# A selective scan on VectorE taken in pairs of tiles, with a new interleaving of all lanes

**Trace summary.** The page is one execution under the profiler, slowest core; times in us unless marked ns, Lnnn a source line. Parts: engine busy times, 40 slices in busy tenths (PEclk is TensorE's granted clock), DMA queues, the critical chain, the costliest instruction groups (busy, mean ns, idle before and its releaser), DMA issues.

```text
span 872.5 us, 8611 instructions; the slowest of 8 cores (854.0 to 872.5 us)
## 1 busy us (share of the span) xinstructions
PE 760.1 (87%) x2718; PEld 322.8 (37%) x2718; DVE 634.8 (73%) x1028; ACT 458.9 (53%) x747; POOL 392.4 (45%) x353
## 2 busy tenths in 40 slices
PE   5988888989889798897998999989869878877797
PEld 2534234322344343232543543324424323323344
DVE  4477046247868788897678999977976799999643
ACT  2011722699743376876445598764448655544141
POOL 4541010033983322855742438563553385567202
PEclk9898997998999997998997989977999799999999
DMA  6050320143124734243137142332324234434000
GB/s 157 1 102 25 49 32 2 24 100 99 61 84 113 161 69 79 53 143 99 59 99 134 31 104 91 112 99 63 95 71 82 65 101 116 119 97 123 19 1 18
DMA packets 36645, 68.73 MB, mean 79 GB/s; under 512 B 3088, under 2 KB 5776, under 8 KB 36472
## 3 DMA queue, kind: packets, MB, share of 16 engines
q1 hardware_dynamic: 36600, 68.19, 31.3%
HBM read 60.43 MB, written 7.60 MB: 78 GB/s over the span
## 4 chain that ended last, share of the span: by engine, by line
PE 39%; DVE 31%; ACT 12%; DMA 6%; issue 6%; POOL 5%; SPq 1%; DVEq 0%; POOLq 0%; ACTq 0%
DVE h L1629 13%; DVE bb L1621 6%; PE yb L1692 6%; PE yb L1678 4%; PE w L537 4%; PE v L905 3%; DVE P L730 3%; DMA Q<-q_parts 3%; DMA q_parts<-P 2%; ACT P L664 2%; PE w L592 2%; PE v L928 2%; PE w L564 2%; ACT dA L1610 2%; POOL hc L1647 2%
## 5 line engine op out<-in xcount | busy, mean ns | idle before, releaser
L1647 POOL TENSOR_TENSOR hc<-h,cx 128x512 f32<-128x512 f32 x192 | 237.2, 1238 | 255.0 <-DVE h L1629 230.5
L1692 PE MATMUL yb<-hc,w_early 128*128 128x512 f32 x384 | 211.4, 652 | 15.6 <-POOL hc L1647 11.4
L1610 ACT ACTIVATE dA<-dt_first,neg_a 128x512 f32<-128x512 f32 x128 | 91.3, 723 | 81.7 <-DVE h L1629 80.9
L1629 DVE TENSOR_TENSOR_SCAN h<-dA,bb 128x512 f32<-128x512 f32 x96 | 116.7, 1216 | 16.0 <-ACT dA L1610 9.2
L1629 DVE TENSOR_TENSOR_SCAN h<-dA,h,bb 128x512 f32<-128x512 f32 x96 | 122.3, 1274 | 7.8 <-ACT dA L1610 2.4
L1678 PE MATMUL yb<-zero 128*128 128x512 bf16 x443 | 113.9, 397 | 6.8 <-DMA w_early<-in_early 6.8
L1621 DVE TENSOR_TENSOR bb<-bb,dtu_first 128x512 f32<-128x512 f32 x128 | 87.2, 681 | 26.5 <-PE bb L1598 22.4
L1692 PEld LDWEIGHTS yb<-hc,w_early 128*128 128x128 f32 x384 | 71.4, 202 | 86.3 <-POOL hc L1647 43.7
L1598 PE MATMUL bb<-bcs,sel 128*128 128x512 bf16 x192 | 75.2, 402 | 22.4 <-DVE h L1629 21.7
L1610 ACT ACTIVATE dA<-dt,neg_a 128x512 f32<-128x512 f32 x64 | 45.9, 720 | 44.1 <-DVE h L1629 44.0
L1678 PEld LDWEIGHTS yb<-zero 128*128 128x128 bf16 x443 | 44.7, 103 | 64.0 <-issue 17.9
(11 more groups left out here) (426 smaller groups left out, 1185.2 us busy)
## 6 DMA issues: line engine op xcount, KB each, us to landing
cx<-c_rows SPq DMA_DIRECT2D x192, 256.0 KB
Q<-q_parts SPq DMA_DIRECT2D x24, 192.0 KB, 5.3
c_rows<-low SPq DMA_DIRECT2D x8, 256.0 KB, 4.5
q_parts<-P SPq DMA_DIRECT2D x9, 192.0 KB, 2.6
xin<-in_x SPq DMA_DIRECT2D x4, 384.0 KB, 7.2
out<-xres SPq DMA_DIRECT2D x4, 384.0 KB, 3.0
w_late<-in_late SPq DMA_DIRECT2D x1, 1513.5 KB, 10.6
K<-k_parts SPq DMA_DIRECT2D x24, 48.0 KB, 5.5
```

What stands on the lines that cost most here:

```text
L1610: nc.scalar.activation(dA[n % DBUF][:, :], dt[p][i2][:, columns(half)], ACT.Exp, scale=neg_a[:, k:k + 1]).then_inc(sc.act.done(f"decay{n}" ...
L1629: nc.vector.tensor_tensor_scan(state_window(n), dA[n % DBUF][:, :], product, carried(n) if half else 0.0, op0=ALU.mult, op1=ALU.add).then_ ...
L1647: nc.gpsimd.tensor_tensor(hc[n % HCBUF][:, :], state_window(n), cx[n % CBUF][:, :], ALU.mult).then_inc(sc.pool.done(f"hc{n}"), 1)
L1692: nc.tensor.matmul(yb[:, :], ident, hc[n % HCBUF][:, :], start=n in GROUP_START, stop=n in GROUP_END).then_inc(ys.pe.done(f"sum{n}"), 1)
```

**Starting point.**

| what | value |
|---|---|
| time, median of 3 runs | 872.47 us (871.35 to 874.37) |
| span of the profiled execution, slowest core | 872.5 us |
| spans of the 8 cores | 854.0 to 872.5 us |
| TensorE busy | 760.1 us (87%) |
| VectorE busy | 634.8 us (73%) |
| ScalarE busy | 458.9 us (53%) |
| GpSimd busy | 392.4 us (45%) |
| chain that ended last | PE 39%, DVE 31%, ACT 12%, DMA 6%, issue 6%, POOL 5% |

**Computes.**

```python
dt = softplus(dt @ dt_proj_w.T + dt_proj_b)
A = -exp(A_log)
def step(h, inp):
    dt_t, B_t, C_t, u_t = inp
    dA = exp(dt_t[..., None] * A)
    h = dA * h + (dt_t * u_t)[..., None] * B_t[:, None, :]
    y = einsum('bdn,bn->bd', h, C_t)
    return (h, y)
...
x = x + L0(gn(x)); x = x + L1(gn(x)); x = x + L2(gn(x)); x = x + L3(gn(x))
```

**Modification.** VectorE's steps of the scan go from product 0, scan 0, product 1, scan 1 to product 0, product 1, scan 0, scan 1, and so on for each pair of tiles. The waits of each step stay as they were. The order strings of all five engines are replaced. Each lane has as many steps on each engine as before (on VectorE 384 of lane C among 982), but TensorE has 598 products of zeros (K) where it had 443, so 1645 letters and not 1490.

```diff
-SCAN_DVE = [f"{what}{n}" for n in range(SLOTS) for what in ("in", "h")]
+SCAN_STEPS = [(what, m) for n in range(0, SLOTS, 2) for what in ("in", "h") for m in (n, n + 1)]
+SCAN_DVE = [f"{what}{n}" for what, n in SCAN_STEPS]
...
 ORDER = {
     "pe": (
-        "KKKKKKKKKKKKFFVKKKKKKKKFFFFFVFFFFKKKKKKKKVKKKKKKKKKKKKKKKKKKKKKKKKKKKKFFKKKKKKKKKKKKKKKKKKKKKKKKKKFFKKKKKKKKKKFFFFFKKA"
...
+        "KKKKKKFKKFVKKKKKKKKKKKKFFVFFFFFFFKKFFKKKKKKKKKKKKKKKKKKKKKKKKKKKKKFKKFVKKKKKKKKKKKAAAAFAAAKAKAKAKAFAAAFAAFAAAKAFAFAAAFFF"
...
-        "AABCCYYYACYCKYCCYAACAABFCYYBBFVVBBKVVCCYYFFFFFFFFFVVBCCYVVVVBCVYYVFBCCYYFFFFFFFFFVBCCYYVBYVVBCYBBVVBBCVVKKYCYCBBVVAAVVVA"
...
+        "YCKAAAAKKKKKKFBCBFCYYVVYBBYFCFVCVFYFYFCFFCFVVYCVVCBYVBFVCBVCFVYYFCFCFFFFFCFCFYVYVCYYVVBCYBYBBVYVVBYBCAACBVAYAYAVAVCVAVAV"
...
         def scan_dve(dve, s, p):
 
-            for n, (i2, half, k) in enumerate(TILES):
+            for what, n in SCAN_STEPS:
+                i2, half, k = TILES[n]
                 product = bb[:, columns(n % 2)]
-                if n in GROUP_START:
-                    dve.wait_ge(md.pool.sem, md.pool.number(s, f"dtu{2 * i2 + half}"))
-                dve.wait_ge(sc.pe.sem, sc.pe.number(s, f"b{n}"))
-                nc.vector.tensor_tensor(product, product, dtu[p][i2][:, columns(half)], ALU.mult).then_inc(sc.dve.done(f"in{n}"), 1)
-                yield
+                if what == "in":
+                    if n in GROUP_START:
+                        dve.wait_ge(md.pool.sem, md.pool.number(s, f"dtu{2 * i2 + half}"))
+                    dve.wait_ge(sc.pe.sem, sc.pe.number(s, f"b{n}"))
+                    nc.vector.tensor_tensor(product, product, dtu[p][i2][:, columns(half)], ALU.mult).then_inc(sc.dve.done(f"in{n}"), 1)
+                    yield
+                    continue
                 dve.wait_ge(sc.act.sem, sc.act.number(s, f"decay{n}"))
```

More of the change, by code:

```diff
@@ L189 @@
     "pe": (
[L190 to L193, removed]
@@ L194 @@
-        "CYCFFFFFFFFFVVCCYYVVVVCYYVCYCVFCYYYFFFFFFFFFVCCYYYVCVVYKKKKKKCKKKKKVVYCVVYCKKYCYCVVVVVAAVVAAVVAAVVAAVVAAVCAVAVCACYYAAYYC"
-        "AAVVVAAVVCAVACYYAAYCAYBBAAVCVYCYACAYCAYCAKKKKCYYKKAKKKAACAKKKCAYACKAACAYCABBAYCAAYAYCABBYAYCAABBAYCAKYACKAACAYYCBAYCABCY"
-        "AABCCYYYACYCKYCCYAACAABFCYYBBFVVBBKVVCCYYFFFFFFFFFVVBCCYVVVVBCVYYVFBCCYYFFFFFFFFFVBCCYYVBYVVBCYBBVVBBCVVKKYCYCBBVVAAVVVA"
-        "AVCAVAVVAAVVVAAVCVCAAVYAAVBAACBBABAYYCAAVVVAAVVAAVCBCYYYBYAAVCVBCBBBCYACAYBAYCYAYCYBYAKBAACABBACYAYAAABBACCAYAACAYAYACBB"
@@ L198 @@
[L198 to L201, removed]
@@ L202 @@
-        "KKKKKKKKKKKKKKKKKKKKKKKKKKKKKKKKBBBBBBBBBBKKBKKKBB"),
-    "act": (
[L204 to L209, removed]
@@ L210 @@
-    "dve": (
[L211 to L218, removed]
+        "KKKKKKFKKFVKKKKKKKKKKKKFFVFFFFFFFKKFFKKKKKKKKKKKKKKKKKKKKKKKKKKKKKFKKFVKKKKKKKKKKKAAAAFAAAKAKAKAKAFAAAFAAFAAAKAFAFAAAFFF"
@@ new lines @@
+        "AAKKKKKKKKKKKKKKKKKKKAAAKAFAAAAAAKAKAAAAKKKKAKAAAAKAKAAAAKKKKAKAAAKKKKKAFAAKKKKKKKKKKKAKKKKKKKKKKKKKKAAAAKKKKKKAAKKKKKAK"
+        "AKAKAKAKAVAKAKAKAKAVKAKAKAKAKAKAKAKAKAKAKAKKKKKVVKKAAKKKKKKKKKVVKKKKVVAVVAVKAKKKAVKAKKKAAAKKKAKKVAVKAAAVVAKKKAKKKAAVVAKV"
+        "AKKKAKKKAAVVAVAVAVAAAVAVAVVVVVAAVVVAVVKKKKKKKKKKKKKKKKKKKACVAAACVKFVFKKKKKKKKKCKKKKCKKKKKKKKKKKCVVYFCVFVYCFCVFYYCFFCFYKC"
+        "YFFKFYVFVFCVFFFCFVFCFFYVVYCVCVYVVKVYCVKCYYYCKKKKKKKKKAAKKAKAKAKACAKAVYAVAKAKAKAVVAYAYAYCKKKVKACAVVKAYAAYAAKAVVVVAAVVVCVC"
@@ new lines @@
+        "VAVAVCAVCVAYAVCVCAAAVYCACVAYYCAYYCYAVVCCVYYACVCVYVCACYYAKAAYACYCAVYAYCKCAVYCACYAYYACCAYBYYCAACYKKKABAYACKKCAAYCYKAYCBBCY"
+        "YCKAAAAKKKKKKFBCBFCYYVVYBBYFCFVCVFYFYFCFFCFVVYCVVCBYVBFVCBVCFVYYFCFCFFFFFCFCFYVYVCYYVVBCYBYBBVYVVBYBCAACBVAYAYAVAVCVAVAV"
+        "CAAVVAVAVACVACYAVVAVAAVCVAVAAKKACAYYAVCVVCYAAYVCVCVKAYYACKCBYAYYCVYCABVAKCYBACAAKKKKKKKKACYCYAYKCYACYYABKKKAYACKKACYAAKC"
+        "ABACYABYCAAACYYYCKABYBACYAAABBACCKKKKAKKCYYCKAAKKKKKCYACYYYYBBCBBCAABACBABCBBBYBKKKVYCVVYYCBYVYVVBVCCVVVBVBCVYYCBBYKKKKK"
@@ new lines @@
+        "KKKVCVKCVVYYKKKKKVYBVVCKKKYBVCBKYVBVCVVCVVVCVYCVVVVCBCVVVVCCYBYYYYCCVVVCBYCYVYVCCVKKBYCBBBBYCBYVYCBCKVYBCYBCYBYYBCCKKKKK"
+        "KKKKKKKBYCBYBCYBYYYKKKKBCBCYKKKKKKKKCYCKKKKKKKKKKKCKKKKCYYKKKKKKKKKKCKKKKCBBBBYCBKKKBKKKBCYBYBBKCBKKCYYKCYBCKKKKBYCKBBCY"
+        "BBYCCKKKKKKKKKKKKBBYCYCBBYYYKCKKKKKBCYYBCBCYYYCYCYYBKKKBCBCBBKKKBCKBCYBYKKCBKCBYBKKKCBKKBYCYBYBCYCKKKKKKKKKKBYBCCKYYKKCK"
+        "KKKKKKKKKKKKKKCYYYYCYCKKKYCBBBBCKKKBYKKCYCBYBBBBCYCBKKKKYKYBYBYBBBBKKKKKKKKKKBBKKBBKKKKKKKKKKKKKKKKKKKBBKKKBKKKKKKKKKKKK"
@@ new lines @@
+        "KKKKKBKKKBBBBKKKBBBBBBBBKKBBBBKKKKKKKKKKKKKKKKKKKKKKKKKKKKKKBBBBBKKKBBBBBKKKBKKKKKKBB"),
+    "act": (
+        "FFFFVFFFFFFFAAAAAAAAFAAAFAAAAAAAAAAAAAAAAAAFAFFAVVAVAVVVAVAVAAVAVAAVAVAAVAAAAAAVAVAVVAAAAVAAAAVAVVAVVAVVVVVVVVCCVCFVFVFC"
+        "VVCCVCVCVVVVVVCVVVCVVVCVVFFVVVVCCCVVFVVFFCCVVCVVCVVCCVVVCVVCAACVCVVACACVACAVCAVAVACVCACAVCVCCAVCVAAVCVVVVCVACAVVVAVCAVAV"
+        "CCAVVVCVCVCACVAAVAVCAVACAACACCCACACVCCCFFVFVVCCCBVBVCBCVVVVBBBBCVCBVCFFBVCVCBCCVFVFVFBCCBVVVCBCVVCCVCVCCVVBVVCVVVCCVAVAC"
+        "VVVCVVVACAVVCVVVAVCBVCVACVABVCVAVBVAVCACCAVCAAAACABCACABCAVACBAABBCACCAACAACCABACCACVAVCBCBBCBVCVVCVVCVVCVCVCCVVVVVCCCVV"
+        "VVVBCCCVBVCCCBBBVCVCVBVCVCVVCBVVBCCBCBCVVVVVVVBVBVVCCBVVVCBVVCVVVBVVBCBCCVBCBCCBBBCCCBCCCCCBBBCVVVCCBCCCCCCCBBCBCBCBCBCB"
+        "CBBBCCCBCBBCCBCBBBCVBBBCBCBCCCCBCCCCBCCCCBBBCCBBBBBBBBBBBBBBBBBBBBBBBBBBB"),
@@ new lines @@
+    "dve": (
+        "VFVFFFFVVFVFFFFFVVVVFVVVFVVVFFFVFFVFFFFFFFFVVFFFFFFFVFAAAAAAAAAAAAAAAAAAAAAAAAAFAAAFFFFFFFFFFFFFAVAAAVAVAAAAAAAAAAAAAAAA"
+        "AAAAVAVVAAAVVVVVVVVVVVVVVVVVVVVVFVVVVVVFVFVVVAFFCCFCFCFCFCFCCCVCCVCCVCCCVCFVCCVVVVVFVCVVVCCVCVCVCVCCVCFCFCFCCVCCVCVCVVCV"
+        "VAVAVAAAAVCAAAAACAAVYAVCVAVVAVAVAVAVVAVAAAAACAAACCCCCCCFCCCCCCCCVCCCCCCCCCCCCVCCCCCCVVYFCVCVCCCVFCCCCCCVCCCYCVCCCVVCVCCC"
+        "CCCCVCBYCCCBCCBCCABFFVFFFBFFVBCCBVVBCVVCCBBCCVBBBCVFBCVVVCBCCBBCCCCCCBBVFCVCVVVCVVCBCVBCVVCCCBFFBCFYVCVVCVVVVCCVVCVAABVA"
+        "ACCACAACACACAACAACACCAACVAAACAAACCAACAAACACCCCVCBCVCVCCVCVYCVCCCBCCVCCCBVCCCCCCCYVCVVCCCBCBCCCCBCBCBCBCCBYBBCCCBCCCCBCBC"
+        "CCBBCCCCVBCCCCCACVBVVCVBVCVVBVCVCVBCCBCCVCCVBCVVVYVVCVCVBVVCBCCVVBVCVVVVCVBBVBVBVCCCBCCBCBVCCBBBCBCBBCCCCCCCCCCCCCCCVBCB"
+        "CBCBCBCBCVVYCCVVCCCVCCCCBVBCCBVBCCYCCBVCBCBCBCBCBBVBBCCBCCCCCBYBCCCBCBCCCCCBVCVCCCCBCBCCBCCBCCBCCBCCCBCBCBBCBCBBBCBCBBCB"
+        "BYBCBBCCCCCCBCBCBBCBCBCCCCCCBCCBCCCCBBCBCBBCBCBCCBCBCBBCCBYCCCBBCCCCBCBCCCCCYBCCCCCCCCCBBCBCBBYBBBBBBBBBBBBBBBBBBBBBBBBB"
@@ L219 @@
         "BBBBBBBBBBBBBBBBBBBBBB"),
     "pool": (
-        "FFFFFFFFFFFFFFFFFFFFFFFFFFFFFFFFFFFFAAAVVVCCCCCCCCCCCCCVVAAAVCVVCVCCCCCFFFCFFFFFFFFFFFFCFFCFVCCCCCCCCCCCCCCCCCCCCCCCCCCC"
-        "VVVCVVCVVCVCCCCCCCCCCCCCCCCCAAACCCCCFFFCFFCFFFFFFFFFFFFCFVCCCCCCCCCCCBCBCCCCCCCCCCCCVVVCVCVVVCVCCCCCCCCCCCCCCCAAACCCCCCC"
-        "CCCCCVCCCCCCCCBCCBCCCCCCCCCCCCCCVVVVVCVVCVCCCCCCCCCCCCCCCCCCCCCCCCCCCCCCCBCCCCBCCCCCCCCCCCCCCCBB"),
+        "FFFFFFFFFFFFFFFFFFFFFFFFFFFFFFFFFFFFAAAVAAAVVCCCFFFFFCFFFFCFFCFFCFFFFVFVVCVCVCVCCCCVCCCCCCCCCCCCCCCCCCCCCCCCCCCCCCCCCCCC"
@@ L224 @@
+        "VVCCVCVVVCAAACCCVVCFFFCFFCFFFFCFFCFFFFCFFFVCCCCCCCCCCCCCCCCCCCCCCCCCCCCCCCCCCVCCVCCCVVCCCVCCVCCCBCCBAAACCCCVVCCCCCVCCCCC"
+        "CCCCCCCCCCCCCCCCCCCCCCCCCVCCCVCCCBCCCBCVCCCVVCVCCCCCCCCCCCCCVCCCCCCCCCCCCVCCCCCCBCCCBCCCCCCCCCBB"),
     "sp": (
-        "FFFAFAAFAFFFAAAAVVCCCCCCCCCVCCCCCCCCCCCCCCCCCCCCCCCFCFFAFVACCACCCCCCCCVVVCCACCCCCCCCCCCCCCCCCCCCCCCCCCCCCCCCCCCCCFFFACAF"
-        "CACCCCCCCVCVVCCACCCBCCCCCCCCCCCCCCCCCCCCCCCCCCCCCCCCCCCCCCCCCCCCCCVVCCCBCCCCCCCCCCCCCCCCCCCCCCCCCCCCCCCCCCCCCCCCCCCCCCBB"),
+        "FFFAFAAAFFAFFAAAVVCCCCCVCCCCCCCCCCCFFFAFAACCCCCCCCVCACCCCCCCCCCCCCCCCCCCCVCCCCCCCVCCCCCCCCCCCCCCCCFCFFAFAACCCCCCCCCCACCV"
@@ L227 @@
+        "CCCCCCCCCCCCCVVCCCCCCCCCCCCCCCCCCCCCCCBCCCCCCCCCCCCCCCCCCCCVCCCCCCVCCCCCCCVCCCCCCCCCCCCCCCCCCCCCCCCCCCCCCCCCCCCCBCCCCCBB"),
 }
```

**Estimate beforehand.** No engine alone was taken to bound the span: VectorE and TensorE wait for each other in turn. 872.5 - 5.5 (hand-over) + 7 (late broadcasts) + 2 (zeros) - 10 (clock) = 866 us, 80% between 848 and 888 us.

**Outcome.** The edit saved 2.4% of the run time.

The changed kernel takes 852.77 us (median of 4 runs, 851.14 to 854.27), the kernel before 873.39 us beside it (4 runs). The ratio is 0.9763, 95% interval 0.9731 to 0.9795: faster by 20.6 us. The forecast was 866 us. All ratios leave out the executions in which one half of the chip ran slower at a lower clock, and those over 1.5% above the fastest of their kernel; the medians leave out none.

A forecast was written before the change was run, and what follows sets the result against it.

The forecast's parts named there:

- the price of the pairs: In VectorE's scan: pairing takes some 5.5 us of idle time off the chain and adds 7 us for second broadcasts.
- the hand-over: VectorE idling between a product and the scan that reads it: some 12 us, about 63 ns a scan; minus 5.5 us.
- late broadcasts: Each pair's second broadcast waits for the scan just before the pair: 96 pairs, half on the chain, 0.15 us each, plus 7 us.
- the clock: Added products of zeros on TensorE fill stretches of fallen granted clock; an estimated rise by 0.015 gives minus 10 us.
- About half of VectorE's time lies on the chain: In VectorE's scan: about 90 of 192 scans, and half of the 96 late broadcasts, counted on the chain that ended last.
- 155 more zeros: On TensorE: 598 products of zeros instead of 443, 40 us more work, plus 2 us on the chain; clock minus 10 us.
- The interleaving of the other lanes: The new order of the lanes other than the scan's, which the prediction could not price: plus or minus 8 us.

**Why the prediction was right in direction and too small.**

The forecast was 866 us for a kernel of 872.5 us, 6.5 us faster; it became 20.6 us faster (873.39 to 852.77 us), inside the range of 848 to 888 us.

The main cause is the pairs, in an order that has room for them. With the new order strings and all their zeros, but single tiles, the kernel took 873.0 us where the kernel before took 875.5 us beside it, 0.35% less; with both parts it takes 2.4% less. The pairs on the old order (in 21 of the 24 pairs of tiles) made it 6.2% slower. Neither part alone gives more than 3 us, together they give 21.

The step that failed is the price of the pairs. The forecast made them a loss of 1.5 us: 5.5 us gained at the hand-over, 7 us lost by late broadcasts. In the new order they were worth a gain of 18 us, uncertain by 3. The forecast drew its gain from the clock instead, so its direction is in part luck.

- **"The hand-over from a product to its scan costs 63 ns, about 90 of the 192 scans lie on the chain, so 5.5 us go."** Too small, for two reasons. The 63 ns are idle time shared out over all 192 scans, but in the kernel before only 86 scans stand directly behind their product: 86 x 0.13 = 11 us is nearly the whole idle time that no other engine ended. And the idle column holds only the gap, not the overlap that is lost: an independent instruction starts about 0.08 us before the record ahead ends, a scan 0.13 us after the product that it reads. Where VectorE waits for nobody, two such single tiles take 3.89 us and a pair 3.57, so 0.16 us a tile. The timeline before, shown below, gives 0.22 us. At 0.16 to 0.22 us, 86 such scans are 14 to 19 us of VectorE's time before, of which half is 7 to 9 us and not 5.5. The Trainium skill, page "VectorE: DVE Perf Modes", section "The DRAIN you can't avoid", says that the next instruction does not start until the pipeline is empty, that one which is not held starts earlier, and that with eight copies a semaphore after each cost nothing extra. In these rows a wait on the product directly ahead does cost, 0.22 us against an independent instruction; for a product and its scan the measurement decides.
- **"The pair's second broadcast comes late, plus 7 us."** Wrong for this kernel, right as a mechanism. With the new order, VectorE waited 15.6 us for broadcasts with single tiles and 18.7 us with pairs: 3 us more, where the forecast had 96 x 0.15 = 14 us, half of it on the chain. With the pairs on the old order it waited 98.6 us, and the kernel took 932.2 us. The forecast took the slack from the rule "broadcast n waits for scan n-2" but not from where the new strings put things: in 46 of the 96 pairs VectorE has an instruction of another lane between the two products, which adds slack.
- **"About half of VectorE's time lies on the chain."** Within the bounds of the measurement. A spare instruction of 0.18 us behind every second scan, 17 us of VectorE in all, cost 9 us (uncertain by 3) in the kernel before and 6 us (uncertain by 5) in the changed one. With the new order and single tiles, 104 scans stand directly behind their product, at 0.16 to 0.22 us each 17 to 23 us of VectorE's time. At a share of 0.35 to 0.5, itself uncertain by 0.2 to 0.3, that is 6 to 11 of the 18 us. The other 7 to 12 us are open. Single tiles may pay them for strings that belong to pairs: VectorE's waits in front of its scans for ScalarE and GpSimd were 17.5 us there and 12.1 us with pairs. That was not told apart.
- **"155 more zeros: plus 2 for TensorE, minus 10 through the clock."** Right in sign, and about in size. The mean clock of the cores rose from 0.937 to 0.950, near the 0.015 that was assumed. With 156 zeros taken out again, the kernel took 0.6% more in one comparison (5 us, uncertain by 5; the medians differ by 8.3 us at clocks of 0.941 and 0.952) and 0.05% in another, wider one. With all 264 zeros of the scan stage out, it took 1.5% more at a clock of 0.915. The Trainium skill, page "TensorE: Matmul & The Clock Gate", Part 1, tells of a gate between 1.2 GHz for an idle array and 2.4 GHz for a busy one. The trace agrees: between 200 and 800 us the mean granted clock was 0.95 with these zeros and 0.89 without them.
- **"The interleaving of the other lanes: plus or minus 8 us."** With zeros and all, the new order without pairs brought 3 us, less than the forecast gave to the zeros alone. In the profiled executions of the changed kernel it starts the first scan 9.4 us later and takes 3.5 us longer behind the last gate, and the scan stage gains 34.1 us.

A theory formed after the result fell too. TensorE's long runs of other products, behind which VectorE waited up to 8.8 us for a broadcast, looked like the loss. With broadcasts moved into these runs in the kernel before, that wait fell from 32.3 to 15.2 us, and the kernel became 0.8% slower, while a wait of the last block's lane grew (`tn` from 6.0 to 15.2 us).

A better price for the hand-over was in VectorE's timeline before:

```profile
362.85 1.22 DVE L1629 TENSOR_TENSOR_SCAN h<-dA,bb 128x512 f32<-128x512 f32 x1 [0.49 <-DVE bb L1621]
363.99 0.67 DVE L1621 TENSOR_TENSOR bb<-bb,dtu_first 128x512 f32<-128x512 f32 x1
364.79 1.22 DVE L1629 TENSOR_TENSOR_SCAN h<-dA,bb 128x512 f32<-128x512 f32 x1
365.93 0.67 DVE L1621 TENSOR_TENSOR bb<-bb,dtu_first 128x512 f32<-128x512 f32 x1
366.51 0.68 DVE L1702 TENSOR_TENSOR y<-yb,sz 128x512 f32<-128x512 f32 x1
```

The scan at 364.79 reads the product at 363.99 and starts 0.80 us after it. The gate at 366.51 does not read the product at 365.93 and starts 0.58 us after it. The difference is 0.22 us.

**What to carry to other kernels.**

Price a dependence between neighbours on one engine by start-to-start times in a stretch without waits, not by the idle column: that column leaves out the overlap that independent neighbours have. Here it shows 0.13 us for a scan directly behind its product, and the loss is 0.16 to 0.22 us. Count in the order how many are really neighbours: here 86 of 192. Where engines execute fixed orders, a change of one engine's sequence and the other engines' orders are one change: apart they gave plus 6.2% and minus 0.35%, together minus 2.4%. Shortening the longest wait in a list need not shorten the kernel; to find out what an engine's time is worth, add a known amount of it and measure.

**What the runs showed of the hardware.**

- On VectorE a 128x512 product that reads nothing of its predecessor started 1.14 us after a scan whose record lasts 1.22 us. A scan that reads the product directly ahead started 0.80 to 0.81 us after a product whose record lasts 0.67 us, an instruction that does not read it 0.58 us after. Two independent products with records of about 0.67 us are one row of 1.30 us, and two scans one of 2.33 us.
- A maximum over 128 columns has a record of 0.26 us, but the next instruction started 0.18 us after it.
- Products of zeros on TensorE paid through the clock. 264 fewer of them lowered the mean granted clock of the cores from 0.950 to 0.915 and cost 1.5%, although TensorE had 42 us less to do between 200 and 800 us.
